# Convolution of a decoder layer: first 128 positions of the products split in high and low parts with three fp32r passes, products stored by term

## The edit

The output of the filter from the first 128 input positions (mb = 0, for all four output blocks) is no longer an fp32 product: the filter row and the first block of `kv` are split into a high part (rounded to fp32r) and a low part (the remainder), and three fp32r passes (high x high, high x low, low x high) replace it. The filter's parts are made once, early in the attention stage, and loaded as Toeplitz blocks beside the fp32 ones; ScalarE makes the high part of `kv`, GpSimd the low part. The six products with mb > 0 stay fp32 and come first. `prod` is stored with the term of the sum in the outer place and j in the inner, instead of j outer and i inner. GpSimd sums 6 rows instead of 10, one head later; VectorE sums 26, reading through a rearranged view.

```diff
--- before.py
+++ after.py
@@ -125,7 +125,11 @@
         zero = sb("zero", [P, C])
         kin = sb("kin", [HK, KP])
         dcol = sb("dcol", [HK, 1])
+        kin_h = sb("kin_h", [HK, KP], F32R)
+        kin_l = sb("kin_l", [HK, KP], F32R)
         krow = nc.dram_tensor("krow", (HK, KP), F32, kind="Internal").ap()
+        krow_h = nc.dram_tensor("krow_h", (HK, KP), F32, kind="Internal").ap()
+        krow_l = nc.dram_tensor("krow_l", (HK, KP), F32, kind="Internal").ap()
         where[0] = cin_at
         cin = sb("cin", [P, NT + 1, C])
         wraw_at = where[0]
@@ -262,10 +266,12 @@
             ahead(0, 0)
             sp.wait_ge(s_const, 9)
             sp.dma_start(xg_rows.rearrange("(n p) c -> p n c", p=P), zero[:].unsqueeze(1).to_broadcast([P, RJOBS * JT, C])).then_inc(s_zero, 16)
-            sp.wait_ge(k_ready, 2)
+            sp.wait_ge(k_ready, 4)
             sp.dma_start(krow, kin[:]).then_inc(s_krow, 16)
+            sp.dma_start(krow_h, kin_h[:].bitcast(F32)).then_inc(s_krow, 16)
+            sp.dma_start(krow_l, kin_l[:].bitcast(F32)).then_inc(s_krow, 16)
             ahead(1, 1)
-            sp.wait_ge(s_krow, 16)
+            sp.wait_ge(s_krow, 48)
             sp.wait_ge(s_zero, 16)
             sp.dma_start(cin[:, 1:NT + 1, :], ctx_tok).then_inc(s_cin, 16)
             with sp.Fori(1, B // 2 - 1) as i:
@@ -309,6 +315,10 @@
             pool.wait_ge(s_k, 32)
             pool.wait_ge(k_ready, 1)
             nc.gpsimd.tensor_tensor(kin[:, P:P + 1], kin[:, P:P + 1], dcol[:], ALU.add).then_inc(k_ready, 1)
+            pool.wait_ge(k_ready, 2)
+            nc.gpsimd.tensor_copy(kin_h[:], kin[:]).then_inc(k_ready, 1)
+            pool.wait_ge(k_ready, 3)
+            nc.gpsimd.tensor_tensor(kin_l[:], kin[:], kin_h[:].bitcast(F32), ALU.subtract).then_inc(k_ready, 1)
 
             def low_parts(b):
                 for k in range(OG // 2):
@@ -814,9 +824,13 @@
         assert where[0] >= wraw_at
         kv = [sb(f"kv{i}", [P, LB * B, PAIRN]) for i in range(2)]
         toep = [sb(f"toep{i}", [P, L]) for i in range(2)]
-        POOL_SUMS = 10
-        half = sb("half", [P, POOL_SUMS, I, I // 2])
-        quarter = sb("quarter", [P, POOL_SUMS, I, I // 4])
+        toep_h = [sb(f"toep_h{i}", [P, L], F32R) for i in range(2)]
+        toep_l = [sb(f"toep_l{i}", [P, L], F32R) for i in range(2)]
+        kv_h = [sb(f"kv_h{i}", [P, B, PAIRN], F32R) for i in range(2)]
+        kv_l = [sb(f"kv_l{i}", [P, B, PAIRN], F32R) for i in range(2)]
+        POOL_SUMS = 6
+        half = sb("half", [P, POOL_SUMS, I // 2, I])
+        quarter = sb("quarter", [P, POOL_SUMS, I // 4, I])
         stats2 = sb("stats2", [P, NT, 6])
         mv2 = sb("mv2", [P, NT, 2])
         ve2 = sb("ve2", [P, NT])
@@ -848,6 +862,8 @@
         s_toep = [sem("s_toep0"), sem("s_toep1")]
         kv_sq = sem("kv_sq")
         kv_ready = sem("kv_ready")
+        kv_high = sem("kv_high")
+        kv_low = sem("kv_low")
         half_ready = sem("half_ready")
         quarter_ready = sem("quarter_ready")
         yp_done = sem("yp_done")
@@ -875,8 +891,9 @@
                     if not first:
                         sp.wait_ge(y_ps, h - 1)
 
-                    src = bass.AP(krow.tensor, 1, [[KP, HK], [1, P], [1, L]])[ds(h, 1)]
-                    sp.dma_start(toep[e][:], src.rearrange("a p l -> (a p) l")).then_inc(s_toep[e], 16)
+                    for rows, to in ((krow, toep[e][:]), (krow_h, toep_h[e][:].bitcast(F32)), (krow_l, toep_l[e][:].bitcast(F32))):
+                        src = bass.AP(rows.tensor, 1, [[KP, HK], [1, P], [1, L]])[ds(h, 1)]
+                        sp.dma_start(to, src.rearrange("a p l -> (a p) l")).then_inc(s_toep[e], 16)
                 for e in range(2):
                     load(e, e, True)
                 with sp.Fori(1, HK // 2) as hp:
@@ -930,24 +947,33 @@
                     pool.wait_ge(ym_done, h + 1)
                     if not first:
                         pool.wait_ge(yp_done, h)
-                    nc.gpsimd.tensor_tensor(half[:], mine[:, :, :, 0:I // 2], mine[:, :, :, I // 2:I], ALU.add).then_inc(half_ready, 1)
+                    nc.gpsimd.tensor_tensor(half[:], mine[:, :, 0:I // 2, :], mine[:, :, I // 2:I, :], ALU.add).then_inc(half_ready, 1)
                     pool.wait_ge(half_ready, h + 1)
-                    nc.gpsimd.tensor_tensor(quarter[:], half[:, :, :, 0:I // 4], half[:, :, :, I // 4:I // 2], ALU.add).then_inc(quarter_ready, 1)
+                    nc.gpsimd.tensor_tensor(quarter[:], half[:, :, 0:I // 4, :], half[:, :, I // 4:I // 2, :], ALU.add).then_inc(quarter_ready, 1)
                     pool.wait_ge(quarter_ready, h + 1)
                     nc.gpsimd.tensor_tensor(yT[:].rearrange("p k b c -> p (k b) c")[:, LB * B - POOL_SUMS:LB * B, ds(I * h, I)],
-                                            quarter[:, :, :, 0], quarter[:, :, :, 1], ALU.add).then_inc(yp_done, 1)
+                                            quarter[:, :, 0, :], quarter[:, :, 1, :], ALU.add).then_inc(yp_done, 1)
+
+                def low_part(h, e):
+                    pool.wait_ge(kv_high, h + 1)
+                    nc.gpsimd.tensor_tensor(kv_l[e][:], kv[e][:, 0:B, :], kv_h[e][:].bitcast(F32), ALU.subtract).then_inc(kv_low, 1)
 
                 products(0, 0, True)
                 products(1, 1, True)
+                low_part(0, 0)
+                low_part(1, 1)
                 products(2, 0, False)
-                sum_over_i(0, 0, True)
+                low_part(2, 0)
                 pool.wait_ge(cT_done, NT)
                 products(3, 1, False)
-                sum_over_i(1, 1)
+                sum_over_i(0, 0, True)
+                low_part(3, 1)
                 with pool.Fori(1, HK // 2 - 1) as hp:
                     for e in range(2):
                         products(2 * hp + e + 2, e, False)
-                        sum_over_i(2 * hp + e, e)
+                        sum_over_i(2 * hp + e - 1, 1 - e)
+                        low_part(2 * hp + e + 2, e)
+                sum_over_i(HK - 3, 1)
                 sum_over_i(HK - 2, 0)
                 sum_over_i(HK - 1, 1)
                 for g in range(NT // LG2):
@@ -970,17 +996,25 @@
                     a = cT[:].rearrange("p k b c -> p (k b) c")
                     nc.scalar.activation(kv[e][:, :, DIAG:PAIRN], a[:, :, ds(I * h, I)], ACT.Square).then_inc(kv_sq, 1)
 
+                def high_part(h, e):
+                    act.wait_ge(kv_sq, h + 1)
+                    act.wait_ge(kv_ready, h + 1)
+                    nc.scalar.activation(kv_h[e][:], kv[e][:, 0:B, :], ACT.Copy).then_inc(kv_high, 1)
+
                 for n in range(NT // 2):
                     ctx_columns(n)
                 act.wait_ge(cT_done, NT // 2)
                 squares(0, 0, True)
                 squares(1, 1, True)
+                high_part(0, 0)
+                high_part(1, 1)
                 for n in range(NT // 2, NT):
                     ctx_columns(n)
                 act.wait_ge(cT_done, NT)
                 with act.Fori(1, HK // 2) as hp:
                     for e in range(2):
                         squares(2 * hp + e, e, False)
+                        high_part(2 * hp + e, e)
 
                 for g in range(NT // LG2):
                     act.wait_ge(shift2_ready, g + 1)
@@ -1007,32 +1041,31 @@
                     q = qT[:].rearrange("p k b c -> p (k b) c")[:, :, ds(I * h, I)]
                     y = psum[:, 4 * e:4 * e + LB, :].rearrange("p k (b n) -> p (k b) n", n=YROW)
                     quad = y[:, :, QUAD:TWO].rearrange("p a (j i) -> p a j i", i=I2)
-                    by_j = quad.rearrange("p a j i -> p a i j")
+                    by_i = quad.rearrange("p a j i -> p a i j")
 
                     def over(part, n):
-                        return part.unsqueeze(2).to_broadcast([P, LB * B, n, n])
+                        return part.unsqueeze(3).to_broadcast([P, LB * B, n, n])
 
                     mult = nc.vector.tensor_tensor
-                    mult(o[:, :, I2:I, 0:I2], quad, over(q[:, :, 0:I2], I2), ALU.mult)
-                    mult(o[:, :, 0:I2, I2:I], by_j, over(q[:, :, I2:I], I2), ALU.mult)
+                    mult(o[:, :, I2:I, I2:I], by_i, over(q[:, :, 0:I2], I2), ALU.mult)
+                    mult(o[:, :, I2:I, 0:I2], quad, over(q[:, :, I2:I], I2), ALU.mult)
                     for g in range(2):
                         at, lo_at, hi_at = TWO + I4 * I4 * g, I2 * g, I2 * g + I4
                         two = y[:, :, at:at + I4 * I4].rearrange("p a (j i) -> p a j i", i=I4)
-                        mult(o[:, :, hi_at:hi_at + I4, lo_at:hi_at], two, over(q[:, :, lo_at:hi_at], I4), ALU.mult)
-                        mult(o[:, :, lo_at:hi_at, hi_at:hi_at + I4], two.rearrange("p a j i -> p a i j"),
-                             over(q[:, :, hi_at:hi_at + I4], I4), ALU.mult)
-
-                    flat = o.rearrange("p a j i -> p a (j i)")
```

(30 more changed lines are left out.)

## What the kernel has to compute

```python
def xattn(k, v, q, ssm_kernel, D, head_dim):        # head_dim = 8
    B, HD, L = k.shape                              # 8, 256, 512
    H = HD // head_dim                              # 32 heads
    k_, v_, q_ = (t.reshape(B, H, head_dim, L) for t in (k, v, q))
    kv = einsum('bhil,bhjl->bijhl', k_, v_)
    y = irfft(rfft(kv, n=2 * L) * rfft(ssm_kernel, n=2 * L), n=2 * L)[..., :L]   # causal convolution along l
    out = y + kv * D[None, None, None, :, None]
    out = einsum('bijhl,bhil->bjhl', out, q_)       # sum over i
    return out.transpose(0, 2, 1, 3).reshape(B, H * head_dim, L)

x = layernorm(x + attn(x, ...))
x = layernorm(x + xattn(ctx, ctx, x, ssm_kernel, D, 8))
x = layernorm(x + ffn(x, ...))
```

## Where the time went without the edit

| what | value |
|---|---|
| time before, median of 3 runs | 1233.56 us (1231.92 to 1240.04) |
| the profiled execution's own time | 1219.68 us |
| its span in the profile | 1217.9 us |
| busy: TensorE matmul, weight load | 1020.0 us (84%), 886.0 us (73%) |
| busy: VectorE, ScalarE, GpSimd | 781.0 us (64%), 486.0 us (40%), 264.9 us (22%) |
| granted TensorE clock, mean | 0.92 |
| granted clock from 401 to 556 us | 1.00 |

### One profiled run, no edit

How to read it: one execution, slowest core, us unless ns; L and a number is a source line. 1 busy time by engine, 2 the same in 40 slices (tenths; PEclk the granted TensorE clock), 3 DMA queues, 4 the chain that set the end, 5 groups by cost and what they waited for, 6 DMA issues and landing times.

```text
span 1217.9 us, 20490 instructions
## 1 busy us (share of the span) xinstructions
PE 1020.0 (84%) x7064; PEld 886.0 (73%) x7080; DVE 781.0 (64%) x1638; ACT 486.0 (40%) x774; POOL 264.9 (22%) x409
## 2 busy tenths in 40 slices
PE   1589878888885999995199998999999999999910
PEld 1367766766664777774199997999999999999810
DVE  6647567767655699999533347346666666666476
ACT  1446356545652100000522232235555655565312
POOL 1311011101131577772000000710000000000264
PEclk9879689989997999998599999899999999999965
DMA  7442994214400112212220001745777777777356
GB/s 278 87 88 59 355 291 96 50 39 86 87 2 17 36 57 55 52 52 80 68 90 36 34 36 44 293 163 188 237 235 233 237 245 233 234 237 227 110 165 197
DMA packets 99825, 164.68 MB, mean 135 GB/s; under 512 B 7224, under 2 KB 54456, under 8 KB 99776
## 3 DMA queue, kind: packets, MB, share of 16 engines
q1 hardware_dynamic: 94656, 147.25, 40.2%
q0 software_dynamic: 5120, 16.78, 4.2%
HBM read 97.73 MB, written 36.78 MB: 110 GB/s over the span
## 4 chain that ended last, share of the span: by engine, by line
PE 43%; DVE 3%; issue 2%; ACT 1%; DMA 1%; POOL 0%; DVEq 0%; ACTq 0%; POOLq 0%
PE psum L1727 27%; PE psum L1745 13%; PE psum L1700 3%; PE psum L1677 1%; DVE got L1621 0%; DVE stats L1632 0%; PE psum L1685 0%; DMA got<-yg,slot_i 0%; DVE fin L1628 0%; ACT xs L1475 0%; POOL got L1406 0%; ACT xh L1439 0%; DMA xrow<-xs 0%; DVE xl L1574 0%; DVE before_t L1540 0%
## 5 line engine op out<-in xcount | busy, mean ns | idle before, releaser
L1108 PE MATMUL psum<-kv,toep 128*128 128x288 f32 x640 | 155.4, 406 | 0.8 <-ACT cT L964 0.8
L1108 PEld LDWEIGHTS psum<-kv,toep 128*128 128x128 f32 x640 | 121.5, 190 | 34.5 <-ACT cT L964 1.0
L1727 PE MATMUL psum<-xh,wh_g 128*128 128x256 f32 (+1 forms) x468 | 136.3, 291 | 10.4 <-DVE wl_u L1567 5.7
L1727 PE MATMUL psum<-xl,wh_u 128*128 128x256 f32 (+1 forms) x468 | 132.8, 284 | 0.0
L1727 PE MATMUL psum<-xl,wh_g 128*128 128x256 f32 (+1 forms) x468 | 132.5, 283 | 0.0
L1727 PE MATMUL psum<-xh,wh_u 128*128 128x256 f32 (+1 forms) x468 | 132.4, 283 | 0.0
L1727 PE MATMUL psum<-xh,wl_u 128*128 128x256 f32 (+1 forms) x468 | 132.3, 283 | 0.0
L1727 PE MATMUL psum<-xh,wl_g 128*128 128x256 f32 (+1 forms) x468 | 132.1, 282 | 0.0
L1406 POOL DMA_INDIRECT got<-yg,slot_i x32 | 34.5, 1079 | 364.7 <-DMA yg<-yout 348.3
L1586 DVE TENSOR_TENSOR hr<-sil,psum 128x256 f32<-128x256 f32 (+1 forms) x117 | 48.7, 416 | 90.5 <-ACT sil L1445 90.4
L1445 ACT ACTIVATE sil<-psum 128x256 f32<-128x256 f32 (+1 forms) x117 | 44.1, 377 | 150.9 <-PE psum L1727 149.2
(11 more groups left out here) (242 smaller groups left out, 2450.4 us busy)
## 6 DMA issues: line engine op xcount, KB each, us to landing
stg_g<-in_wg SPq DMA_DIRECT2D x23, 704.0 KB, 4.5
stg_u<-in_wu SPq DMA_DIRECT2D x23, 704.0 KB, 4.4
xg<-zero SPq DMA_DIRECT2D x1, 11776.0 KB, 34.7
stg_d<-in_wd SPq DMA_DIRECT2D x23, 512.0 KB, 4.1
xrow<-xg SPq DMA_DIRECT2D x23, 512.0 KB, 5.3
yg<-yout SPq DMA_DIRECT2D x23, 512.0 KB, 4.9
toep<-krow SPq DMA_DIRECT2D x32, 256.0 KB, 3.1
xrow<-xs SPq DMA_DIRECT2D x16, 512.0 KB, 3.1
```

The source lines that it names most:

```text
L1108: ins = mm(psum[:, 4 * e + lb, :].rearrange("p (b n) -> p b n", n=YROW)[:, :, 0:PAIRN], toep[e][:, d], kv[e][:, mb * B:(mb + 1) * B, :], s ...
L1727: ins = mm(psum[0:w, f, i * J:(i + 1) * J], ww[j.wp][i][:, k, f0:f0 + w], xx[j.e][:, k, :], start=(k == 0 and ww is wh and xx is xh), stop ...
```

## Expected

TensorE was taken to bound the convolution's 32 heads, VectorE close behind; with TensorE at 4.5 us, VectorE 4.4 to 4.6 and loads 4.7, the likeliest head was 4.65 us: 0.2 x 32 = 6.4 us gained, 1227 us, range 1218 to 1258.

## Timing with the edit

New time over old: 1.0434, so slower.

| | before | after |
|---|---|---|
| time, median | 1232.74 us (4 runs) | 1285.32 us (1280.61 to 1295.15, 4 runs) |
| ratio, 95% interval | | 1.0434 (1.035 to 1.0517) |
| profiled execution: time, span | 1219.68, 1217.9 us | 1283.41, 1281.5 us |
| convolution, TensorE's first to last start | 401.1 to 556.1 us: 155.0 us, 4.84 us a head | 414.9 to 616.5 us: 201.6 us, 6.30 us a head |
| from there to the end of the span | 661.8 us | 665.0 us |

The kernel became 52.6 us slower. In the convolution lie 201.6 - 155.0 = 46.6 us of it, and 3.2 us in the stretch behind it, where VectorE's last two sums still run (TensorE's next product there waits 10.0 us for the last sum, against 6.3 us before).

The account below looks back on a forecast made before the run.

Parts of the forecast that it names:

- The likeliest side: Whole kernel: a time within 1% of before, chance 0.55; faster by over 1% had 0.12, slower by over 1% 0.33.
- TensorE's part: Convolution: four of a head's ten fp32 products become twelve fp32r passes of 0.13 us; a head costs 4.5 us, 0.35 less.
- The scattered writes: VectorE's two last multiplications, 0.48 us each: stored by term, at least the last becomes contiguous and gives 0.15 us back.
- The sum's rate: VectorE's sum in the convolution: four more rows, 256 elements at 1.12 ns each, cost 0.29 us more.
- strongest rival: VectorE's sum stepping 32 bytes pays 1.6 ns an element: 2.7 us, a head 5.4 us, end near 1251 us; chance 4 in 10.
- The load's term: Toeplitz rows loaded three times, 768 KB a head, land in about 4.9 us, judged by 704 KB in 4.5 us elsewhere.
- The method: With two buffers, a load and one head's products make two heads: (4.9 + 4.5) / 2 = 4.7 us.
- GpSimd was no limit: GpSimd in the convolution: with fewer sums and one subtraction more, it should stay below the other limits.

## Afterwards

### Why the prediction was wrong

The main cause: two changes that each put a head at 5.8 to 6.1 us, above the 4.84 us of before. One is VectorE's sum, which now steps 32 bytes from element to element: 3.26 us in the changed kernel, 1.87 us for the same 1664 elements read in memory order. The other is the filter's Toeplitz rows loaded three times for each head. With the extra loads taken away the time was 1.0368 of before, with the sum read in memory order 1.0313, with both 1.0002, against 1.0434 for the change as it is. The losses do not add: VectorE sums while TensorE waits for the loads, so a head takes about the longer of the two, and mending either one alone gives back little.

A third thing came with the loads. Behind 11 of TensorE's waits in the changed kernel the granted clock fell to 0.50, and the six fp32 products of such a head took about 4.5 us instead of 2.7. By an estimate from these rows, 11 x 1.8, that is some 20 us of the convolution's 201.6. Without the extra loads the clock never fell, and the convolution took 184.8 us with the strided sum still in it. No run separates the clock's falls from the loads that go ahead of them.

- **The time.** 1227 us was forecast, 1218 to 1258 as the range; it became 1285 us. The likeliest side was wrong, and the range was too low because even its slow end counted one of the two losses alone, and too cheaply: the strided sum alone was put near 1251 us, and the two runs with the strided sum and without the extra loads took 1265.81 us (the old kernel) and 1276.66 us (the changed one).
- **TensorE's part was right.** Four fp32 products as twelve fp32r passes were to make a head 4.5 us instead of 4.85. With both losses taken away the first ten heads took 4.50 us each, and the passes started 0.13 us apart, as forecast. The later heads took 4.7 us, as VectorE, forecast at 4.4 to 4.6 us a head, needed 4.7 even with its sum in memory order. Over all 32 heads that made 4.64 us, and 6.6 us less than the convolution's 155.0 us.
- **The scattered writes were right.** Stored by term, both last multiplications went from about 0.64 us to 0.415; start to start they went from 0.48 us to 0.33, the 0.15 us that was counted on for at least the last of them.
- **The sum's rate failed.** The forecast carried 1.12 ns an element from the contiguous sum over to the strided one and took 0.29 us more for four more rows. Measured: 1.96 ns an element (3.26 us / 1664), so VectorE's sum grew by 1.68 us. The forecast named this as its strongest rival, but at the price of the scattered writes, 1.6 ns. With the strided sum alone in the old kernel 1408 elements took 2.68 us, 1.90 ns each, and the time was 1.0258 of before. The Trainium skill, Advanced Engine Details and Errata, SBUF Cachelines, states a penalty where each access falls in another 16-byte line; the trace agrees, for reads too (3.26 us against 1.87).
- **The load's term was mis-sized.** 4.9 us for the three loads of a head were taken from a single load of 704 KB in another stage. In the kernel before, one load of these rows, 256 KB, landed in 3.1 us. Three of them are issued 0.42 and 0.48 us apart, and the last lands 5.3 us after its own issue: TensorE could start 528.09 - 521.4 = 6.7 us after the buffer came free. The method, one load and one head's products for two heads, was right: with the sum read in memory order, two heads took 11.2 to 11.9 us where the clock stayed at 1.00, about 6.7 us of load and 4.6 to 4.8 us of products.
- **The products behind a late load are often slower, and that was missed.** The forecast took 4.5 us for a head's products at the clock of before. In one head of the changed kernel TensorE stood still for 2.29 us before them, the granted clock then fell to 0.50 (1.2 GHz), and the six fp32 products took 4.5 us instead of 2.7; the whole head took 6.28 us. With the sum read in memory order and the three loads kept, two heads with such a fall took 12.9 to 13.2 us. In the run without the extra loads TensorE waited before more heads, but at most 1.4 us, and the clock stayed at 1.00 throughout.
- **GpSimd was no limit**, as forecast: with both losses taken away it was busy for 22.34 of 25 us, and no long wait for its sums or its low part shows there. In the changed kernel TensorE waited for GpSimd's products of `kv` twice, 4.8 us in all.

What stays open: the convolution alone accounts for 46.6 us and the stretch behind it for 3.2 us of the 52.6; the rest is within the spread of the runs. In the four runs that mend a loss or put one into the old kernel, 6 to 12 us of the difference to the median of before lie in neither stretch, and no run shows where they come from; the profiled execution of the kernel before was itself 13 us quicker than its median. Why the last of three loads takes 5.3 us where one alone takes 3.1 is not shown either: no run parts the order of issue from the sharing of the DMA engines. And without both losses the 6.6 us won in the convolution did not show in the whole time (0.9961 to 1.0043); the stage before it differs by more than that between executions.

### What to carry to other kernels

When a layout is turned so that one engine writes better, price the engine that reads it: a read with a step of 32 bytes cost VectorE 1.7 times the time of the same read in memory order, and the scatter of its writes, visible before the change, was the hint. Price a multiplied load by the landing of its last piece, issue by issue, and follow it around the buffer loop: release, landing, products, release. And where two limits lie close together, undo both before judging either: here each alone gave back 9 to 13 us of 53, and both gave back all of it. Last, a wait on TensorE can cost more than its length: look at the granted clock behind it.

### What the runs showed of the hardware that was not expected

The granted clock fell within a head of the changed kernel: after 2.29 us without a pass it was 0.50 from about 529 to 532 us and 1.00 again from 533 us. Such a fall cost nearly 2 us more in the products behind the wait. It did not follow every wait, and the wait's length alone does not decide it: in the changed kernel it came behind 11 of 15 waits of 1.8 us or more, among them one of 1.83 us, while one of 2.21 us was followed by products at 1.00.

While GpSimd prepares the filter's parts (1.66 and 2.39 us, once, early in the attention stage), VectorE's work beside it takes longer. In the kernel before each of these operations takes 1.2 to 1.3 us; in the changed kernel, on VectorE and GpSimd:

```profile
28.43 1.62 DVE L486 TENSOR_SCALAR wraw<-wraw 128x2048 f32<-128x2048 f32 x1
29.04 2.39 POOL L321 TENSOR_TENSOR kin_l<-kin,kin_h 32x640 fp32r<-32x640 f32 x1
30.08 2.44 DVE L487 TENSOR_SCALAR wtern<-wraw 128x2048 bf16<-128x2048 f32 x1
...
35.01 1.23 DVE L487 TENSOR_SCALAR wtern<-wraw 128x2048 bf16<-128x2048 f32 x1
```

VectorE's operation beside GpSimd's took 2.44 us, and the same operation on the next weights 1.23 us once GpSimd had finished. The first projection started at 42.02 us instead of 40.21. VectorE's multiplications in the convolution, of which many also run beside GpSimd, took 0.690 to 0.693 us each in all 32 heads.
